# The end of a kernel's first stage, put in another order: two Tanh together, value roundings between tile copies, four PSUM banks for the turned values

## The chip, the cores and the metric

The kernel runs on all 8 cores of one Trainium2 chip (two dies of four cores). Every core runs the same program on its own share of the tokens; nothing is exchanged between cores. The metric is the device time of one launch in microseconds, set by the slowest core. Lower is better.

## The reference, cut to what matters

Two transformer layers run over x (32 x 64 tokens of 256) with a context of the same shape. The first layer is a cross attention whose queries, keys, values and probabilities are rounded to integers, and then a feed-forward net with ternary weights:

```python
q = (x @ Wq + bq).reshape(1, B * N, H, hd)
kv = (cond @ Wkv + bkv).reshape(1, -1, 2, H, hd)
q, k = _fq_sym(q, axis=-1), _fq_sym(k, axis=-1)   # a step per row and head
v = _fq_sym(v, axis=2)                            # a step per column, over all 2048 tokens
...
s = jnp.mean(jnp.abs(w))                          # of each of w1, w2, w3
wq = jnp.round(jnp.tanh(w / (s + EPS))) * jnp.arctanh(s)
```

`_fq_sym` takes s = max|x| / 127 along its axis and returns round(x / s) * s. The second layer (attention with rotary positions and a window, then a gated net) is not touched by the change.

## The kernel before, in words

The program is a row of blocks. Inside a block each engine runs its own list of instructions in the order in which they are written, and semaphores are the only tie between engines; a barrier over all engines ends a block. The first block, `l0_keys_values`, makes keys, values and queries for the first layer. Then `l0_attention` runs 32 rounds (16 heads, 2 query tiles) over all 2048 context tokens; then come projection and feed-forward, and the second layer.

The first block handles the context in four groups of 512 tokens. For each group TensorE makes keys into `ps_k` (two PSUM banks), VectorE finds each head's largest absolute value, rounds to int8 and writes the rounded keys back as float (`keys`, lines 557 to 570). Each float is cut into three bf16 parts: ScalarE writes the first two (`high`, `mid`), GpSimd takes differences (lines 527 and 529). TensorE turns the parts, tile by tile, into one of three PSUM banks `ps_t` (line 394), and VectorE and ScalarE copy the turned tiles to `kT` or `qT` in alternation: even tiles by VectorE (line 579), odd ones by ScalarE (line 457). Tile i reuses the bank of tile i - 3, so TensorE waits for that copy. Tiles 0 to 3 are key group 0, 4 to 7 group 1, 8 to 11 the queries, 12 to 15 group 2 and 16 to 19 group 3.

The values are made with channels on partitions, 512 tokens at a time (`values`, line 373), and ScalarE moves them to `vT` (line 452), which has two halves of channels (index 0 and 1). VectorE finds each channel's largest value in four pieces (`largest_values`, line 574), then the step `v_step` (line 624) and its inverse (line 625). Rounding is two passes: multiply and add a large constant, then subtract it. For half 1 VectorE does both (lines 626, 627). For half 0 ScalarE does the first (line 509) and VectorE the second (line 630). At the end TensorE turns the rounded values (line 406), eight blocks to a bank, into two banks `ps_v` in alternation, and VectorE (line 634) and ScalarE (line 514) copy them to `v_int`.

Beside this the block prepares the three feed-forward weights. ScalarE sums their absolute values, TensorE adds them up over partitions into a part of one of the tile banks (`ps_sum`), VectorE makes mean, inverse and two more levels (`weight_levels`, lines 588 to 595), and ScalarE runs one Tanh of 128 x 2048 for each weight (`cut_weights`, line 468). The results are first read in the attention stage.

The change is in the lists of the engines near the end of this block. ScalarE's before, from the first Tanh on, is lines 497 to 515; VectorE's is lines 612 to 634.

Of the kernel before, what the change touches and what calls it, by code (L numbers as in the profile page):

```python
# [13 lines left out]
ACT = mybir.ActivationFunctionType  # L14
# [34 lines left out]
def need(eng, sem, n):  # L49

    if n > 0:
        eng.wait_ge(sem, n)
# [169 lines left out]
def l0_keys_values(k):  # L222
# [35 lines left out]
    mean = k.sb("w_mean", [P, NW])  # L258
# [7 lines left out]
    ps_small = k.ps("ps_small", [P, 512])  # L266
    kamax, kstep, qamax, qstep = [ps_small[:, n * GT * H0:n * GT * H0 + m] for n, m in enumerate((GT * H0, GT * H0, NT * H0, NT * H0))]
# [12 lines left out]
    (v_made, vT_ready, v_steps, v_rounded, v16_ready, v_turned, v_by_vec, v_by_act) = k.sems(  # L280
        "v", "made vT_ready steps rounded v16_ready turned by_vec by_act")
# [19 lines left out]
    with nc.Block() as block:  # L301
# [25 lines left out]
        def _(pe):  # L327
# [69 lines left out]
            def turn_values():  # L397
                pe.wait_ge(v16_ready, KB)
                per = 1024 // D
                for n in range(2 * TURNS // per):  # L400
                    need(pe, (v_by_vec, v_by_act)[n % 2], n // 2)
                    turned = ps_v[n % 2][:].bitcast(BF16).rearrange("p (i c n) -> p i c n", i=per, c=KB)
                    for i in range(per):
                        m, r = divmod(n * per + i, 2)
                        for c in range(KB):
                            last = pe.transpose(turned[:, i, c, :], vT16[:, c, m * 2 * P + r:(m + 1) * 2 * P:2], k.ident16[:])
                    last.then_inc(v_turned, 1)
# [28 lines left out]
        def _(act):  # L436
# [29 lines left out]
            def cut_weights(j):  # L466
                act.wait_ge(winv_ready, 1)
                act.activation(k.tern8[:, j], w123[:, j], ACT.Tanh, scale=winv[:, j:j + 1]).then_inc(k.tern8_ready, 1)
# [28 lines left out]
            cut_weights(0)  # L497
            high(2)
# [8 lines left out]
            cut_weights(1)  # L507
# [4 lines left out]

            act.wait_ge(v_turned, 2)
            act.activation(flat(k.v_int[:, 2:4]), ps_v[1][:].bitcast(BF16), ACT.Copy).then_inc(v_by_act, 1)
            cut_weights(2)

# [26 lines left out]
        def _(vec):  # L543
# [37 lines left out]
            def move_group(g):  # L581
                move_tiles(GROUP_TILES[g], GROUP_TILES[g] + GT)

            def weight_levels():

                link = vec_chain(k, vec)
                vec.wait_ge(totalled, 1)
                link(vec.tensor_scalar(mean[:], ps_sum, 1.0 / (FF * D), None, ALU.mult))
                vec.sem_inc(sum_read, 1)
                link(vec.tensor_scalar(winv[:], mean[:], 1e-8, None, ALU.add))  # L590
                vec.reciprocal(winv[:], winv[:]).then_inc(winv_ready, 1)
                link(vec.tensor_scalar(plus[:], mean[:], 1.0, None, ALU.add))
                link(vec.tensor_scalar(minus[:], mean[:], -1.0, 1.0, ALU.mult, ALU.add))
                link(vec.reciprocal(minus[:], minus[:]))
                vec.tensor_tensor(k.ratio[:], plus[:], minus[:], ALU.mult)
# [19 lines left out]
            largest_values(0)  # L615
            largest_values(1)
            move_tiles(QUERY_TILES, QUERY_TILES + 2 * NT)
            largest_values(2)
# [7 lines left out]
            link(vec.tensor_scalar(vT[:, 1, :], vT[:, 1, :], vinv[:, 1:2], ROUNDER, ALU.mult, ALU.add))  # L626
            vec.tensor_scalar(vT16[:, 1, :], vT[:, 1, :], ROUNDER, None, ALU.subtract).then_inc(v16_ready, 1)
            move_group(2)
            vec.wait_ge(v_rounded, 1)
            vec.tensor_scalar(vT16[:, 0, :], vT[:, 0, :], ROUNDER, None, ALU.subtract).then_inc(v16_ready, 1)  # L630
            move_group(3)
            for n in (0, 2, 3):
                vec.wait_ge(v_turned, n + 1)
                vec.tensor_copy(flat(k.v_int[:, 2 * n:2 * n + 2]), ps_v[n % 2][:].bitcast(BF16)).then_inc(v_by_vec, 1)
# [1264 lines left out]
```

## Time and profile before

| what | us |
|---|---|
| median of 3 runs | 274.76 (274.54 to 276.6) |
| the profiled execution | 275.73 |
| its span, slowest core (core 0) | 274.0 |
| spans of the 8 cores | 269.6 to 274.0 |

| stretch of core 0, us | TensorE busy | VectorE | ScalarE | GpSimd |
|---|---|---|---|---|
| 0 to 38.7, first stage to the last keys | 30.56 | 23.31 | 19.71 | 16.10 |
| 38.7 to 66.4, its end | 20.54 | 22.28 | 22.78 | 8.53 |
| 66.4 to 160, attention | 65.54 | 90.29 | 86.44 | 71.16 |
| 160 to 210, projection and feed-forward | 33.97 | 41.85 | 23.70 | 32.60 |
| 210 to 274, second layer | 56.23 | 42.49 | 20.63 | 35.87 |

The profile is one execution, and its page and trace show the slowest core. The span runs from the first instruction to the last; the execution's own time is 1.73 us longer. Busy time counts an engine's own instructions, not its waits. In the timeline an instruction may start a little before the end of the one in front of it on the same engine. The granted clock is the share of full speed (2.4 GHz) that TensorE was given.

### The profile page before, as it was taken

The page shows a single profiled execution, that of the slowest core. Times are in us where ns is not written, and L with a number is a line of the kernel's source. Part 1 is how long each engine was busy: PE and PEld are TensorE (multiplying, and loading weights), DVE is VectorE, ACT ScalarE, POOL GpSimd, SP SyncE. Part 2 cuts the span into 40 slices and gives each one's busy share as a digit, 9 for nine tenths or more (in the row PEclk, how much of TensorE's full clock was granted, in tenths as well). Part 3 has the DMA queues.
Part 4 walks back from the last instruction along what each step waited for, and adds up shares of the span by engine and source line. Part 5 has one row for each costly group of instructions (what it writes and reads, how often), then busy time and mean ns, then how long its engine had stood idle before and what let it go on. Part 6 is the DMA issues. An engine that isn't in the chain of part 4 may idle for free. (4 is left out here: it accounts for less than half of the span.)

```text
span 274.0 us, 5030 instructions; the slowest of 8 cores (269.6 to 274.0 us)
## 1 busy us (share of the span) xinstructions
PE 206.8 (76%) x1945; PEld 137.5 (50%) x1945; DVE 220.2 (80%) x445; ACT 173.3 (63%) x207; POOL 164.2 (60%) x115
## 2 busy tenths in 40 slices
PE   3589998846559766776676598765648999798795
PEld 3465685544225443343343475522426889464474
DVE  1668589795998999999999967959997449847685
ACT  3307859879698999999989952695511153444410
POOL 7006536601356887997996759587493995797000
PEclk9999999979997999999999977997995799999999
DMA  3999200000999950000000003000000000000001
GB/s 85 279 263 320 51 1 0 2 0 26 136 140 257 244 221 7 2 0 2 0 2 1 4 2 115 0 2 0 0 0 4 0 0 5 0 0 2 0 0 38
DMA packets 9908, 15.15 MB, mean 55 GB/s; under 512 B 1341, under 2 KB 7549, under 8 KB 9662
## 3 DMA queue, kind: packets, MB, share of 16 engines
q1 hardware_dynamic: 7550, 13.28, 17.0%
q0 software_dynamic: 2336, 1.57, 4.8%
q8 instruction: 15, 0.25, 0.4%
q14 instruction: 7, 0.06, 0.1%
HBM read 16.16 MB, written 0.26 MB: 60 GB/s over the span
## 5 line engine op out<-in xcount | busy, mean ns | idle before, releaser
L1020 DVE TENSOR_SCALAR_CACHE_REDUCE neg_scores<-ps_s,neg_q_step 128x1024 f32<-128x1024 f32 x64 | 80.2, 1280 | 2.7 <-PE ps_s L967 2.7
L1088 POOL TENSOR_SCALAR probsT<-words 128x2048 bf16<-128x2048 uint8 x31 | 58.5, 1897 | 21.1 <-ACT words L943 13.2
L1049 ACT ACTIVATE probs<-neg_scores,exp_bias 128x2048 uint8<-128x2048 f32 x32 | 63.8, 1996 | 2.5 <-DVE exp_bias L1025 2.5
L967 PE MATMUL ps_s<-kT,qT 128*128 128x512 bf16 x128 | 36.1, 387 | 7.1 <-DVE neg_scores L1020 5.2
L977 PE MATMUL ps_w<-ident,probs 128*128 128x128 bf16 x244 | 19.3, 223 | 17.2 <-DVE words L941 10.0
L977 PEld LDWEIGHTS ps_w<-ident,probs 128*128 128x128 bf16 x244 | 14.9, 99 | 30.1 <-issue 25.9
L527 POOL TENSOR_TENSOR rest<-kf,parts 128x1024 f32<-128x1024 f32 x4 | 8.5, 2128 | 23.7 <-ACT parts L442 23.7
L943 ACT ACTIVATE words<-ps_w 128x1024 uint16<-128x1024 uint16 x20 | 20.3, 1016 | 3.2 <-PE ps_w L977 3.2
L342 PE MATMUL ps_k<-w_qkv,condT 128*128 128x256 f32 x64 | 18.1, 417 | 4.8 <-DMA condT<-in_condT 4.6
L674 POOL TENSOR_TENSOR g_hat<-g_w,g_inv 128x1024 bf16<-128x1024 bf16 x6 | 11.4, 1901 | 16.6 <-issue 9.5
L991 PE MATMUL ps_o<-v_int,probsT 128*128 128x16 bf16 x512 | 17.7, 170 | 4.3 <-POOL probsT L1088 2.3
L967 PEld LDWEIGHTS ps_s<-kT,qT 128*128 128x128 bf16 x128 | 9.1, 97 | 20.5 <-DVE neg_scores L1020 15.4
L991 PEld LDWEIGHTS ps_o<-v_int,probsT 128*128 128x128 bf16 x512 | 16.2, 97 | 5.2 <-POOL probsT L1088 3.0
L342 PEld LDWEIGHTS ps_k<-w_qkv,condT 128*128 128x128 f32 x64 | 12.1, 210 | 9.1 <-DMA w_qkv<-in_W_k 4.8
L373 PE MATMUL ps_v<-condT,w_qkv 128*128 128x512 f32 x32 | 14.5, 595 | 0.0
L684 POOL TENSOR_TENSOR g_hat<-g_hat,g_w 128x1024 bf16<-128x1024 bf16 x6 | 13.6, 2266 | 0.4
L685 POOL TENSOR_TENSOR g_w<-g_w,g_hat 128x1024 bf16<-128x1024 bf16 x6 | 13.5, 2242 | 0.5
L394 PE MATMUL ps_t<-ident,parts 128*128 128x128 bf16 x128 | 9.4, 240 | 5.5 <-DVE kT L579 4.5
L394 PEld LDWEIGHTS ps_t<-ident,parts 128*128 128x128 bf16 x128 | 8.7, 109 | 6.8 <-DVE kT L579 4.9
L1491 ACT ACTIVATE a_qn<-ps_aq 128x512 f32<-128x512 f32 x4 | 2.4, 597 | 15.0 <-PE ps_aq L1691 15.0
L677 POOL TENSOR_TENSOR g_hat<-g_hat,g_scale 128x1024 bf16<-128x1024 bf16 x6 | 11.4, 1899 | 0.5
L529 POOL TENSOR_TENSOR parts<-rest,parts 128x1024 bf16<-128x1024 f32 x4 | 8.5, 2131 | 5.2 <-ACT parts L446 5.2
(296 smaller groups left out, 506.6 us busy)
## 6 DMA issues: line engine op xcount, KB each, us to landing
w_o<-in_W_oH SPq DMA_DIRECT2D x1, 2048.0 KB, 24.0
condT<-in_condT SPq DMA_DIRECT2D x3, 512.0 KB, 9.7
w<-in_L_ffn_w1T SPq DMA_DIRECT2D x1, 1024.0 KB, 13.4
w<-in_L_ffn_w2T SPq DMA_DIRECT2D x1, 1024.0 KB, 14.8
w<-in_L_ffn_w3T SPq DMA_DIRECT2D x1, 1024.0 KB, 18.1
g_w<-in_L_ffn_w_gate_up POOLq DMA_DIRECT2D x1, 1024.0 KB, 15.0
uqT<-in_W_uqT SPq DMA_DIRECT2D x1, 768.0 KB, 13.7
wqr<-in_W_qr_twice SPq DMA_DIRECT2D x1, 768.0 KB, 19.6
```

The lines of the kernel that those rows point to most:

```text
L342: pe.matmul(ps_k[:, i, :], condT[:, b, tok], w[:, b, D:2 * D], start=(b == 0), stop=False)
L373: last = pe.matmul(ps_v[n % 2][:], w[:, b, 2 * D + c * P:2 * D + (c + 1) * P], condT[:, b, j * 512:(j + 1) * 512], start=(b == 0), stop=(b ...
L394: last = pe.transpose(ps_t[i % TURNED][:, a, :], rows[:, a, :], k.ident16[:])
L684: link(pool.tensor_tensor(hat, hat, w, ALU.subtract))
L685: pool.tensor_tensor(w, w, hat, ALU.add).then_inc(k.g_made, 1)
L943: eng.activation(to, source, ACT.Copy).then_inc(words_by_act, 1)
L967: last = pe.matmul(ps_s[m % SLOTS][:, j * 512:(j + 1) * 512], k.qT[:, t, h % 2, h // 2, :], k.kT[:, h // 2, cols], start=True, stop=True)
L977: last = pe.transpose(to, rows[:, b * P:(b + 1) * P], k.ident16[:])
L991: last = pe.matmul(k.ps_o[:, n * HD0:(n + 1) * HD0], probsT[:, n % BUFS, b, r, :], k.v_int[:, b, r, h * HD0:(h + 1) * HD0], start=(b + r = ...
L1020: vec.tensor_scalar(neg[:, n % NEGS, c * HALF:(c + 1) * HALF], ps_s[m % SLOTS][:], k.neg_q_step[:, t, h:h + 1], None, ALU.mult, ALU.min, a ...
L1049: act.activation(probs[:, n % BUFS, :], neg[:, n % NEGS, :], ACT.Exp, bias=bias[:, n % BUFS:n % BUFS + 1], scale=-1.0, accum_out=k.expsum[ ...
L1088: pool.tensor_scalar(probsT[:, n % BUFS], flat(words[:, n % WORD_BUFS]).bitcast(U8).rearrange("p (b n r) -> p b r n", r=2, n=P), 1.0, 0.0, ...
```

## The change

It touches only the first block; line numbers below are those of the kernel before.

- The second Tanh (`cut_weights(1)`) moves from behind the query tiles to right behind the first one. The third goes in front of ScalarE's copy of turned values, which becomes its last instruction.
- `weight_levels` reads the sum in PSUM three times and no longer makes a `mean` in SBUF: the inverse is one operation and a reciprocal. The semaphore that frees the bank is raised a few operations later.
- VectorE finds three largest values ahead of the query tiles, not two.
- VectorE's roundings are put between its copies of tiles: first pass on half 1, tile 12, second pass, tiles 14 and 16, the pass on half 0, tile 18. The second pass waits on a semaphore for the first.
- The turned values go to four banks, the two of `ps_v` and the two of `ps_k`, so TensorE does not wait for copies between them. VectorE copies three banks, ScalarE the last.

```diff
+    v_banks = [bank.bitcast(BF16) for bank in (ps_v[0][:], ps_v[1][:], flat(ps_k[:, 0:2]), flat(ps_k[:, 2:4]))]
...
                 pe.wait_ge(v16_ready, KB)
+                pe.wait_ge(k_read, NG)
                 per = 1024 // D
                 for n in range(2 * TURNS // per):
-                    need(pe, (v_by_vec, v_by_act)[n % 2], n // 2)
-                    turned = ps_v[n % 2][:].bitcast(BF16).rearrange("p (i c n) -> p i c n", i=per, c=KB)
+                    turned = v_banks[n].rearrange("p (i c n) -> p i c n", i=per, c=KB)
...
             cut_weights(0)
+            cut_weights(1)
             high(2)
...
             move_tiles(QUERY_TILES, QUERY_TILES + 2 * NT)
-            cut_weights(1)
             act.wait_ge(v_steps, NV + 3)
...
-            act.wait_ge(v_turned, 2)
-            act.activation(flat(k.v_int[:, 2:4]), ps_v[1][:].bitcast(BF16), ACT.Copy).then_inc(v_by_act, 1)
             cut_weights(2)
+            act.wait_ge(v_turned, 4)
+            act.activation(flat(k.v_int[:, 6:8]), v_banks[3], ACT.Copy)
...
-                link(vec.tensor_scalar(mean[:], ps_sum, 1.0 / (FF * D), None, ALU.mult))
+                link(vec.tensor_scalar(winv[:], ps_sum, 1.0 / (FF * D), 1e-8, ALU.mult, ALU.add))
+                vec.reciprocal(winv[:], winv[:]).then_inc(winv_ready, 1)
+                vec.tensor_scalar(plus[:], ps_sum, 1.0 / (FF * D), 1.0, ALU.mult, ALU.add)
+                link(vec.tensor_scalar(minus[:], ps_sum, -1.0 / (FF * D), 1.0, ALU.mult, ALU.add))
                 vec.sem_inc(sum_read, 1)
-                link(vec.tensor_scalar(winv[:], mean[:], 1e-8, None, ALU.add))
-                vec.reciprocal(winv[:], winv[:]).then_inc(winv_ready, 1)
-                link(vec.tensor_scalar(plus[:], mean[:], 1.0, None, ALU.add))
-                link(vec.tensor_scalar(minus[:], mean[:], -1.0, 1.0, ALU.mult, ALU.add))
...
-            largest_values(0)
-            largest_values(1)
+            for j in range(3):
+                largest_values(j)
             move_tiles(QUERY_TILES, QUERY_TILES + 2 * NT)
-            largest_values(2)
             largest_values(3)
...
-            link(vec.tensor_scalar(vT[:, 1, :], vT[:, 1, :], vinv[:, 1:2], ROUNDER, ALU.mult, ALU.add))
+            first = GROUP_TILES[2]
+            vec.tensor_scalar(vT[:, 1, :], vT[:, 1, :], vinv[:, 1:2], ROUNDER, ALU.mult, ALU.add).then_inc(v_by_vec, 1)
+            move_tiles(first, first + 2)
+            vec.wait_ge(v_by_vec, 1)
             vec.tensor_scalar(vT16[:, 1, :], vT[:, 1, :], ROUNDER, None, ALU.subtract).then_inc(v16_ready, 1)
-            move_group(2)
+            move_tiles(first + 2, first + 6)
             vec.wait_ge(v_rounded, 1)
             vec.tensor_scalar(vT16[:, 0, :], vT[:, 0, :], ROUNDER, None, ALU.subtract).then_inc(v16_ready, 1)
-            move_group(3)
-            for n in (0, 2, 3):
+            move_tiles(first + 6, first + 8)
+            for n in range(3):
                 vec.wait_ge(v_turned, n + 1)
-                vec.tensor_copy(flat(k.v_int[:, 2 * n:2 * n + 2]), ps_v[n % 2][:].bitcast(BF16)).then_inc(v_by_vec, 1)
+                vec.tensor_copy(flat(k.v_int[:, 2 * n:2 * n + 2]), v_banks[n])
```

VectorE's list at the end of the first block, before, from the first two maxima to the last tile copies (`vmax` are the maxima, `qT` and `kT` the turned tiles, `vT` both the values and their rounded copy):

```order
L574 TENSOR_REDUCE vmax<-vT 128x2 [waits v_vT_ready] x2
L579 COPY qT<-ps_t 128x1024 [waits tile_turned] x2
L574 TENSOR_REDUCE vmax<-vT 128x2 [waits v_vT_ready] x2
L623 TENSOR_REDUCE vmax<-vmax 128x2 [waits v_steps]
L624 TENSOR_SCALAR v_step<-vmax 128x2 [waits v_steps]
L625 RECIPROCAL vinv<-v_step 128x2 [waits v_steps]
L626 TENSOR_SCALAR vT<-vT,vinv 128x2048 [waits v_steps]
L627 TENSOR_SCALAR vT<-vT 128x2048 [waits v_steps]
L579 COPY kT<-ps_t 128x8x128 [waits tile_turned] x2
L630 TENSOR_SCALAR vT<-vT 128x2048 [waits v_rounded]
L579 COPY kT<-ps_t 128x8x128 [waits tile_turned] x2
```

The same place on VectorE in the changed kernel, whose line numbers are 1 to 3 lower here:

```order
L573 TENSOR_REDUCE vmax<-vT 128x2 [waits v_vT_ready] x3
L578 COPY qT<-ps_t 128x1024 [waits tile_turned] x2
L573 TENSOR_REDUCE vmax<-vT 128x2 [waits v_vT_ready]
L620 TENSOR_REDUCE vmax<-vmax 128x2 [waits v_steps]
L621 TENSOR_SCALAR v_step<-vmax 128x2 [waits v_steps]
L622 RECIPROCAL vinv<-v_step 128x2 [waits v_steps]
L624 TENSOR_SCALAR vT<-vT,vinv 128x2048 [waits v_steps]
L578 COPY kT<-ps_t 128x8x128 [waits tile_turned]
L627 TENSOR_SCALAR vT<-vT 128x2048 [waits v_by_vec]
L578 COPY kT<-ps_t 128x8x128 [waits tile_turned] x2
L630 TENSOR_SCALAR vT<-vT 128x2048 [waits v_rounded]
L578 COPY kT<-ps_t 128x8x128 [waits tile_turned]
```

One maximum has gone ahead of the two query copies, and the three passes over the values now have tile copies between them.

ScalarE's list in the same stretch, as the difference from before to the change (`parts` is `mid(3)`, `tern` a Tanh, `vT` the rounding of half 0, `v_int` the copy of turned values):

```order
 L446 ACTIVATE parts<-rest 128x32x2x16
 L457 ACTIVATE qT<-ps_t 128x1024 x2
-L468 ACTIVATE tern<-w,w_inv 128x2048
 L509 ACTIVATE vT<-vT,consts,vinv 128x2048
 L457 ACTIVATE kT<-ps_t 128x8x128 x4
-L514 ACTIVATE v_int<-ps_v 128x1024
 L468 ACTIVATE tern<-w,w_inv 128x2048
+L514 ACTIVATE v_int<-ps_k 128x1024
```

The Tanh in front of the rounding is gone from here (it stands behind the first one, much earlier), and the copy of turned values has moved behind the last Tanh.

## Rows read from the trace of the kernel before

**Rows 1.** Timeline, core 0, end of the first stage: start, length, engine, line; idle before.
```profile
52.44 1.92 ACT L457 ACTIVATE qT<-ps_t 128x1024 bf16<-128x1024 bf16 x2
52.61 2.13 POOL L529 TENSOR_TENSOR parts<-rest,parts 128x1024 bf16<-128x1024 f32 x1 [1.17 <-ACT parts L446]
...
54.24 2.00 ACT L468 ACTIVATE tern<-w,w_inv 128x2048 int8<-128x2048 f32 x1
...
55.21 0.17 DVE L624 TENSOR_SCALAR v_step<-vmax 128x2 f32<-128x2 f32 x1
...
55.61 1.29 DVE L626 TENSOR_SCALAR vT<-vT,vinv 128x2048 f32<-128x2048 f32 x1
56.14 2.09 ACT L509 ACTIVATE vT<-vT,consts,vinv 128x2048 f32<-128x2048 f32 x1
56.94 1.23 DVE L627 TENSOR_SCALAR vT<-vT 128x2048 bf16<-128x2048 f32 x1
58.08 1.28 DVE L579 COPY kT<-ps_t 128x1024 bf16<-128x1024 bf16 x2
...
58.82 3.81 PE L394 MATMUL ps_t<-ident,parts 128*128 128x128 bf16 x40 [3.73 <-DVE kT L579]
...
59.89 1.02 ACT L457 ACTIVATE kT<-ps_t 128x1024 bf16<-128x1024 bf16 x1 [0.75 <-PE ps_t L394]
...
62.47 1.06 PE L406 MATMUL ps_v<-ident,vT 128*128 128x128 bf16 x16
...
63.59 1.02 ACT L514 ACTIVATE v_int<-ps_v 128x1024 bf16<-128x1024 bf16 x1
...
64.49 2.00 ACT L468 ACTIVATE tern<-w,w_inv 128x2048 int8<-128x2048 f32 x1
...
66.76 1.28 ACT L1053 ACT_TABLE_LOAD   x1 [0.27 <-PEq L301]
```

**Rows 2.** Timeline, attention's last spreading on core 0, then its first and last on core 1.
```profile
160.06 1.23 DVE L1040 CAST probsT<-ps_w 128x1024 bf16<-128x1024 uint8 x1 [1.02 <-PE ps_s L977]
...
68.00 1.28 ACT L1053 ACT_TABLE_LOAD   x1 [0.27 <-PEq L301]
...
161.29 1.23 DVE L1040 CAST probsT<-ps_w 128x1024 bf16<-128x1024 uint8 x1 [1.01 <-PE ps_s L977]
```

**Rows 3.** Timeline, VectorE of core 0 around the query copies.
```profile
51.14 0.69 DVE L579 COPY qT<-ps_t 128x1024 bf16<-128x1024 bf16 x1 [1.80 <-PE ps_t L394]
...
52.64 2.34 DVE L574 TENSOR_REDUCE vmax<-vT 128x2 f32<-128x1024 f32 x2
```

**Rows 4.** Timeline, core 0, the weight levels and what stands behind the first Tanh.
```profile
36.49 0.17 DVE L590 TENSOR_SCALAR w_inv<-w_mean 128x3 f32<-128x3 f32 x1
36.57 2.14 POOL L529 TENSOR_TENSOR parts<-rest,parts 128x1024 bf16<-128x1024 f32 x1 [1.75 <-ACT parts L446]
...
36.96 1.78 DVE L592 TENSOR_SCALAR w_plus<-w_mean 128x3 f32<-128x3 f32 x1
...
39.55 0.69 DVE L579 COPY kT<-ps_t 128x1024 bf16<-128x1024 bf16 x1 [0.21 <-PE ps_t L394]
...
40.96 1.06 ACT L442 ACTIVATE parts<-kf 128x1024 bf16<-128x1024 f32 x1 [2.05 <-PE ps_t L394]
```

**Rows 5.** TensorE, core 0: windows (length, busy, granted clock, DMA), then timeline.
```profile
58.50:59.00 0.50, 0.18 (x2) 0.50 0.00 0
...
82.50:83.00 0.50, 0.50 (x17) 0.50 1.02 261
...
79.86 0.61 PE L977 MATMUL ps_w<-ident,probs 128*128 128x128 bf16 x8 [0.48 <-ACT words L943]
82.41 0.59 PE L991 MATMUL ps_o<-v_int,probsT 128*128 128x16 bf16 x16 [1.95 <-ACT kvT L832]
```

**Rows 6.** Timeline, TensorE, the start of the second attention on core 0, then core 1.
```profile
210.31 3.75 PE L1687 MATMUL ps_aq<-qc,wqr 96*128 96x256 f32 x8 [0.76 <-PEq L1166]
...
211.13 1.97 PE L1687 MATMUL ps_aq<-qc,wqr 96*128 96x256 f32 x8 [0.76 <-PEq L1166]
```

More of the change, by code:

```diff
@@ L257, in l0_keys_values @@
     asum = k.sb("w_asum", [P, NW])
-    mean = k.sb("w_mean", [P, NW])
     winv = k.sb("w_inv", [P, NW])
@@ L279, in l0_keys_values @@
     tile_turned, tile_by_vec, tile_by_act = k.sems("tile", "turned by_vec by_act")
-    (v_made, vT_ready, v_steps, v_rounded, v16_ready, v_turned, v_by_vec, v_by_act) = k.sems(
-        "v", "made vT_ready steps rounded v16_ready turned by_vec by_act")
+    (v_made, vT_ready, v_steps, v_rounded, v16_ready, v_turned, v_by_vec) = k.sems(
+        "v", "made vT_ready steps rounded v16_ready turned by_vec")
     abs_ready, totalled, sum_read, winv_ready = k.sems("w", "abs_ready totalled sum_read inv_ready")
```

## The prediction

> **What bounds the kernel now.** I read three views in this order: busy time by stage, the timeline around the end of the first stage, and the same stretch engine by engine. By stage no engine is full at the end of the first stage, so its length is a chain that changes engines. The chain of the whole kernel that the profile follows back begins only at 210 us and says nothing on this stage, so I read the stage's end from its own timeline [rows 1].
>
> There ScalarE comes last. It runs a Tanh at 54.24, then the rounding of the first value half from 56.14, four copies of turned tiles, its copy of turned values at 63.59, and a Tanh that starts at 64.49 and ends at 66.49. The next stage's first ScalarE work comes 0.27 us later, at 66.76. TensorE in turn waits for VectorE: it sat idle for 3.73 us before 58.82, because the tile bank it needed was not copied out until VectorE had done two passes over the values (55.61 and 56.94) and then one copy at 58.08.
>
> Does a shorter first stage shorten the kernel? The attention stage takes the same time whenever it begins. On core 0 it goes from the table load at 66.76 to VectorE's last spreading at 160.06, which is 93.30 us; on core 1 from 68.00 to 161.29, which is 93.29 [rows 1, 2]. Core 1 comes 1.24 us later at the start and 1.23 us later at the end. So I carry what the first stage gains through attention in full.
>
> **The change, part by part.**
>
> *Third maximum ahead of the query tiles.* VectorE waits 1.80 us for TensorE before the first query copy at 51.14, and two maxima take 2.34, one 1.17 [rows 3]. The third one fits into that wait and costs nothing; if the wait were shorter than 1.17 us, the query copies would slip by the rest. Behind the query copies one maximum is left instead of two, so the step of the values (55.21, line 624) is due 1.17 us earlier, at 54.04.
>
> It does not get all of that. From 52.61 GpSimd runs a subtraction of 2.13 us, until 54.74 [rows 1]. The kernel shows once what such a small VectorE operation does beside it: `w_plus`, 3 columns from SBUF to SBUF, took 1.78 us where the same form took 0.17 just before, and it ended at 38.74, as GpSimd's subtraction of 36.57 ended at 38.71 [rows 4]. Line 624 is the same form: SBUF to SBUF, two constants. So I let it end at 54.77 and the large rounding start at 55.00 (it starts 0.23 after the end of line 624 today), which is 0.61 us earlier than 55.61, not 1.17. The bounds are 1.17 (not held) and 0.61 (held). I take the held one, since the row is the same form on the same pair of engines.
>
> The Trainium skill ("Advanced Engine Details and Errata", VectorE Performance Modes, Mode Summary) says the same in general: VectorE's second SBUF port is shared with GpSimd, so an operation in a two-port mode, with source and destination in SBUF, and GpSimd's block each other. The trace agrees with its 1.78 against 0.17 us. By this rule the gain of the moved maximum is halved; without it the end would come 0.56 us earlier still.
>
> *Weight levels.* `w_plus` and `w_minus` now read PSUM and one dependent step goes. By the row above this frees 1.6 us of VectorE, but VectorE then waits for TensorE's first tile anyway, at 39.55 [rows 4]. I cost it at nothing. The level's reciprocal comes some 0.3 us earlier, which the next part uses.
>
> *Two Tanh together.* One Tanh takes 2.00 us and a following one starts 0.1 before its end. The first would start near 36.6, the second ends near 40.5. ScalarE then goes on with `high(2)`, which waits for TensorE until 40.96 after an idle time of 2.05 us [rows 4]. The second Tanh lies in that wait with 0.45 us to spare: nothing. If that cover is gone, each 0.1 us moves `high(2)`, GpSimd's two subtractions behind it and ScalarE's first tile copies. In exchange the Tanh at 54.24 is gone from in front of the rounding. ScalarE is free at 54.36, after the query copies of 52.44, and the rounding now waits for the step of the values: it starts at 55.00, not 56.14. That is 1.14 us.
>
> *Value roundings between tile moves, from 55.00 on.* VectorE: first pass 1.29, until 56.29; copy of tile 12 (0.69, starting 0.09 before that end), until 56.89; second pass 1.23, until 58.03; copy of tile 14 until 58.63. ScalarE: rounding 2.09, until 57.09; tile 13 until 58.02; tile 15 until 58.96. TensorE gets its bank for tile 15 at 56.94 instead of 58.82, and tile 16 follows at 58.07, when tile 13 has been copied. Nothing else is queued behind VectorE's new wait on its own first pass: the pass is over before the copy is.
>
> Now the clock. In the profiled execution the granted clock is at its lower level (0.50, 1.2 GHz) in 58.50:59.00, after those 3.73 us of idle TensorE [rows 5]. Eight transposes take 0.61 at the full level; the ones from 58.82 took until 59.89, when ScalarE's copy could start: 1.07. After the change TensorE is idle 1.9 us, busy 0.6, idle 0.5. The nearest place is 78 to 82 us: eight transposes at 79.86, then 1.95 idle, and the clock is at 0.50 in 82.50:83.00 too. So I take it that the clock still falls near 58.4.
>
> At the low level tiles 16 to 19 end at about 58.9, 59.7, 60.6 and 61.4. VectorE copies tile 16 until 59.56, makes its last pass of 1.22 until 60.7 and copies tile 18 until 61.4. ScalarE copies tile 17 from 59.75 until 60.76 and tile 19 from 61.47 until 62.49. Then the last Tanh (2.00) from 62.40 until 64.40, and its copy of turned values (1.02) until 65.3.
>
> *Value turns in four banks.* The 32 transposes have no wait between them any more. They start at 61.3 and end by 63.7 with the clock up again as it was at 62.47 (16 in 1.06). VectorE's three copies end by 64.1, before ScalarE. The two waits they lose stood beside the last Tanh, so this part is worth what it lets ScalarE do: its value copy no longer holds up the Tanh and a turned bank. No price of its own.
>
> **The sum.** ScalarE ends at 65.3 instead of 66.49: 1.2 us, of which 1.14 is its earlier rounding. The profiled execution took 275.73 us (span 274.0 and 1.73 around it) and would take 274.5. It was one of the longer ones; the median of the runs is 274.76, and from it I forecast 273.5.
>
> Bounds: at the full clock tile 19 is turned at 60.35 and ScalarE ends at 64.2, a gain of 2.3. With no wait at all ScalarE needs 8.6 us from 55.00 (2.09, four times 1.02, 2.00 and 1.02 less overlaps of 0.1), so 63.6 and a gain of 2.9. From the other side, if the clock stayed low through the value turns, the 32 would take some 3.6 us (eight in 1.07 alone, a little less when they follow one another), the last bank would be there at 64.9 and ScalarE would end at 65.9, a gain of 0.6.
>
> **The rivals.**
>
> *The clock does not fall.* For it: TensorE's gap of 3.73 us is split in two. Against it: the clock fell at 82 us after a shorter gap with a burst in front [rows 5]. It gives the gain of 2.3, so 272.5; with line 624 not held, up to 2.9, so 271.9.
>
> *No gain: the end only changes its last step.* ScalarE keeps all its work, and its value copy is now the last one, behind the Tanh. If `high(2)` slips, or the turns run at the low clock, 0.6 us or less is left: 274.2 to 274.8. For it: the margin of 0.45 us is small. Against it: the wait it lies in ends by TensorE, whose order there is unchanged.
>
> *Slower: the low clock moves to the start of the second attention.* On core 0 the first eight matmuls of line 1687 ran at half the clock and took 3.75 us from 210.31; on core 1 they took 1.97 [rows 6]. That is 1.8 us on the slowest core, and only where a period of low clock lies over them. Everything behind the first stage moves by 1.2 us against these periods. If the median execution, which I take to have been without it, now pays this on its slowest core, the time is 274.76 - 1.2 + 1.8 = 275.4; it decides as soon as that core pays more than 1.2. Against it: one core of two shown pays it now, so the move can as well take it away.
>
> **How the numbers follow.** Forecast (gain 1.2, own range 273.0 to 274.1): 0.50. Clock stays up or line 624 is not held (271.9 to 272.9): 0.22. Little or no gain (274.2 to 274.8): 0.13. Slower by the later clock (275.0 to 276.0): 0.15. The range of 271.9 to 275.2 leaves out most of the last case and what lies below the second. One per cent is 2.75 us, about what a measurement of this kernel can tell from no change. Only the low end of the second case passes it, with some of the runs' own spread (274.54 to 276.6): faster 0.10, slower 0.03, within 0.87.
>
> **What would show each step.** In the profile of the changed kernel the step of the values (its line 621, 624 before) should take about 0.7 us and end with GpSimd's subtraction near 54.77; if it takes 0.17, the hold is wrong. ScalarE's rounding should follow it at once, with no Tanh in front. `high(2)` should still start near 40.96. TensorE's idle time before tile 15 should be 1.9, not 3.7 us, and the granted clock there says which of the first two cases holds. ScalarE's copy of the last bank should end the stage 9 to 10.5 us after the step. The prediction is wrong if that end moves by less than 0.6 or more than 2.9 us, or if attention no longer takes 93.3 us.

## The result, and the profile after

The changed kernel takes 273.9 us (median) where the kernel before, run beside it, takes 276.11: a ratio of 0.9912 with an interval of 0.9882 to 0.9941, so 1.6 to 3.3 us less. The forecast was 1.2 us less. The time is that of the slowest of eight cores and carries the runs' spread, so three more measures are used below. The **stretch** of a core is the time from ScalarE's small Tanh ahead of the weights (line 496 in both kernels) to the next stage's first table load (line 1053): it holds everything that the change moves, except the weight levels. **Behind** is a core's span from that table load on. The **mean span** is the mean of all eight cores over all undisturbed executions; it is 271.84 us before (87 executions) and 268.90 after (15). An execution counts as undisturbed when neither die is slowed as a whole and its time is within 1.5% of the kernel's fastest.

In the two profiled executions the stretch fell from 30.90 to 28.76 us on the mean core. What lies behind went from 203.8 to 204.2.

The end of the first stage on core 1, the slowest core of the changed kernel's profile, in the timeline (start, length, engine, line; idle before). Its times run 0.26 us later than those of core 0 before [rows 1, 3, 4]; that is read from ScalarE's start on `high(2)` (line 442), which did not move on any core but one: 4.56 us after the small Tanh before and after.

```profile
36.65 0.19 ACT L496 ACTIVATE tanh_preload<-bias_v 128x2 f32<-128x2 f32 x1
36.73 0.13 DVE L589 TENSOR_SCALAR w_plus<-ps_t 128x3 f32<-128x3 f32 x1
36.83 2.14 POOL L528 TENSOR_TENSOR parts<-rest,parts 128x1024 bf16<-128x1024 f32 x1 [1.76 <-ACT parts L446]
36.84 3.90 ACT L468 ACTIVATE tern<-w,w_inv 128x2048 int8<-128x2048 f32 x2
37.09 0.17 DVE L592 RECIPROCAL w_minus<-w_minus 128x3 f32<-128x3 f32 x1 [0.17 <-DVE w_minus L590]
37.30 1.69 DVE L593 TENSOR_TENSOR w_ratio<-w_plus,w_minus 128x3 f32<-128x3 f32 x1
41.21 1.06 ACT L442 ACTIVATE parts<-kf 128x1024 bf16<-128x1024 f32 x1 [0.48 <-PE ps_t L394]
...
51.39 0.69 DVE L578 COPY qT<-ps_t 128x1024 bf16<-128x1024 bf16 x1 [0.68 <-PE ps_t L394]
52.87 2.13 POOL L528 TENSOR_TENSOR parts<-rest,parts 128x1024 bf16<-128x1024 f32 x1 [1.17 <-ACT parts L446]
54.14 0.16 DVE L620 TENSOR_REDUCE vmax<-vmax 128x2 f32<-128x8 f32 x1
54.34 0.69 DVE L621 TENSOR_SCALAR v_step<-vmax 128x2 f32<-128x2 f32 x1
55.26 2.10 ACT L509 ACTIVATE vT<-vT,consts,vinv 128x2048 f32<-128x2048 f32 x1 [0.64 <-DVE vinv L622]
57.20 0.62 PE L394 MATMUL ps_t<-ident,parts 128*128 128x128 bf16 x8 [1.85 <-DVE kT L578]
58.41 2.97 PE L394 MATMUL ps_t<-ident,parts 128*128 128x128 bf16 x32 [0.58 <-ACT kT L457]
61.41 1.02 ACT L457 ACTIVATE kT<-ps_t 128x1024 bf16<-128x1024 bf16 x1 [0.68 <-PE ps_t L394]
62.33 2.00 ACT L468 ACTIVATE tern<-w,w_inv 128x2048 int8<-128x2048 f32 x1
64.23 1.02 ACT L514 ACTIVATE v_int<-ps_k 128x1024 bf16<-128x1024 bf16 x1
65.50 1.28 ACT L1053 ACT_TABLE_LOAD   x1 [0.26 <-PEq L301]
...
158.35 1.22 DVE L1040 CAST probsT<-ps_w 128x1024 bf16<-128x1024 uint8 x1 [1.01 <-PE ps_s L977]
163.93 0.35 DVE L1233 RECIPROCAL share<-expsum 128x32 f32<-128x32 f32 x1 [1.14 <-PEq L958]
```

Read it against the rows of before, with the 0.26 taken off. The two Tanh stand in one row (3.90 us), and 0.48 of the 2.05 us wait is left before `high(2)`. The third maximum has gone into VectorE's wait for the query tiles: 0.68 is left of 1.80 [rows 3]. The step of the values takes 0.69 us and ends at 54.77, where GpSimd's subtraction ends at 54.74. Two small operations from SBUF inside such a subtraction were not held: the reduction just before the step (0.16 us) and a reciprocal of the weight levels (0.17). ScalarE's rounding starts at 55.00 (before: 56.14). TensorE waits 1.85 us before tile 15, not 3.73. ScalarE's last instruction is the value copy, which ends at 65.25, less 0.26 is 64.99; before it was the Tanh at 66.49.

The granted clock on the same core (windows of TensorE: length, busy time and count, granted clock, then DMA share and rate):

```profile
58.50:59.00 0.50, 0.50 (x9) 1.00 0.00 0
59.00:59.50 0.50, 0.50 (x10) 0.80 0.00 0
59.50:60.00 0.50, 0.50 (x8) 0.50 0.00 0
...
62.00:63.00 1.00, 1.00 (x15) 0.64 0.08 16
63.00:64.00 1.00, 0.86 (x16) 1.00 0.00 0
```

It still falls to its lower level, as in [rows 5], though a little later. But other cores of the same execution show other things. On core 3 it never falls, and the last 32 transposes (tiles 16 to 19) take 2.04 us, not 2.97:

```profile
57.01 0.62 PE L394 MATMUL ps_t<-ident,parts 128*128 128x128 bf16 x8 [1.85 <-DVE kT L578]
58.21 2.04 PE L394 MATMUL ps_t<-ident,parts 128*128 128x128 bf16 x32 [0.59 <-ACT kT L457]
```

And before, the low clock that lasted 3.4 us on core 0 lasted twice as long on cores 2, 6 and 7. Core 2 of the kernel before, in windows:

```profile
57.00:57.50 0.50, 0.00 (x0) 0.62 0.00 0
...
61.00:62.00 1.00, 1.00 (x13) 0.50 0.00 0
62.00:63.00 1.00, 1.00 (x12) 0.50 0.00 0
63.00:64.00 1.00, 1.00 (x12) 0.53 0.00 0
64.00:65.00 1.00, 0.76 (x10) 1.00 0.00 0
```

Those three cores had a stretch of 31.73 to 31.79 us, the other five 30.24 to 30.57.

### The profile page after: what moved, and what is told of

It is laid out like the page before. It is cut to its first block and busy times, and to the rows that moved or that the text cites. A ratio compares the mean times of both kernels' runs of the same rounds, so it can differ in the third digit from the quotient of the medians.

```text
span 272.5 us, 5030 instructions; the slowest of 8 cores (266.8 to 272.5 us)
## 1 busy us (share of the span) xinstructions
PE 208.8 (77%) x1945; PEld 138.5 (51%) x1945; DVE 218.5 (80%) x444; ACT 173.5 (64%) x207; POOL 164.6 (60%) x115
## 5 line engine op out<-in xcount | busy, mean ns | idle before, releaser
L342 PE MATMUL ps_k<-w_qkv,condT 128*128 128x256 f32 x64 | 18.8, 430 | 4.4 <-DMA condT<-in_condT 4.2
L561 DVE TENSOR_REDUCE ps_small<-ps_k 128x64 f32<-128x1024 f32 x4 | 4.9, 1230 | 8.2 <-PE ps_k L329 8.2
```

What stands on the lines that cost most here:

```text
L342: pe.matmul(ps_k[:, i, :], condT[:, b, tok], w[:, b, D:2 * D], start=(b == 0), stop=False)
```

## The experiments

All twelve measured against the kernel before on the same chip. Stretch and behind are means over the cores of one profiled execution, the mean span is over all undisturbed ones. The runs were made on more than one chip: beside e1 to e4 the kernel before has a mean span of 271.91 us, beside e5 to e8 271.59 and beside e9 to e12 271.94, so rows of different groups compare to some 0.3 us.

| kernel | stretch | behind | mean span | ratio to before (interval) |
|---|---|---|---|---|
| before | 30.90 | 203.8 | 271.84 | 1 |
| changed | 28.76 | 204.2 | 268.90 | 0.9912 (0.9882 to 0.9941) |
| e1, third maximum back | 29.74 | 203.5 | 270.30 | 0.9955 (0.9924 to 0.9986) |
| e2, second Tanh back | 30.53 | 205.7 | 272.47 | 1.0018 (0.9990 to 1.0047) |
| e3, roundings back | 29.82 | 204.0 | 270.06 | 0.9952 (0.9923 to 0.9980) |
| e4, two banks | 29.27 | 204.7 | 269.61 | 0.9931 (0.9884 to 0.9978) |
| e5, step read from PSUM | 28.08 | 203.4 | 268.58 | 0.9895 (0.9858 to 0.9932) |
| e6, gap filled | 27.77 | 204.2 | 269.50 | 0.9962 (0.9933 to 0.9990) |
| e7, before, gap filled | 29.08 | 204.8 | 269.42 | 0.9883 (0.9839 to 0.9926) |
| e8, e5 and e6 and all copies on VectorE | 27.17 | 205.7 | 268.99 | 0.9900 (0.9866 to 0.9934) |
| e9, changed, a copy more | 29.64 | 206.1 | 271.18 | 0.9981 (0.9949 to 1.0014) |
| e10, e6, a copy more | 28.85 | 203.3 | 268.91 | 0.9919 (0.9877 to 0.9962) |
| e11, e6, two copies more | 29.77 | 203.0 | 271.07 | 0.9963 (0.9932 to 0.9994) |
| e12, before, a copy more | 31.54 | 205.3 | 273.38 | 1.0051 (1.0025 to 1.0077) |

### One part undone at a time: e1 to e4

**e1.** The third maximum behind the query copies again:

```diff
-            for j in range(3):
+            for j in range(2):
                 largest_values(j)
             move_tiles(QUERY_TILES, QUERY_TILES + 2 * NT)
+            largest_values(2)
             largest_values(3)
```

> The change with one part undone: the third maximum stands behind the query copies again. I read the stretch on ScalarE from the small Tanh that loads the table (line 496) to the next stage's table load; it is 30.2 to 31.8 us on the 8 cores before (mean 30.9) and 27.2 to 29.4 with the change (mean 28.8). My theory: GpSimd's subtraction holds the step of the values, so the moved maximum is worth 0.6 and not 1.2 us. Here the step must take 0.17 us again, its inverse must end 0.6 us later than in the change (19.2 instead of 18.6 us after the small Tanh), and the mean stretch is 29.4. Rival 1, no hold: 1.2 us later, mean 30.0. Rival 2, ScalarE's own work sets the end and the step has slack: no change, 28.8.

The step takes 0.17 us again, and its inverse ends 19.17 us after the small Tanh, not 18.58: 0.59 later. The move of a maximum of 1.17 us is worth 0.6 in front of the step, because GpSimd's subtraction ends there; the stretch of 29.74, 0.3 more than expected, is 0.6 above that of the changed kernel's cores with one period of low clock (mean 29.15). That agrees with the hold.

**e2.** The second Tanh behind the query tiles again:

```diff
             cut_weights(0)
-            cut_weights(1)
             high(2)
...
             move_tiles(QUERY_TILES, QUERY_TILES + 2 * NT)
+            cut_weights(1)
             act.wait_ge(v_steps, NV + 3)
```

> The change with one part undone: the second Tanh stands in front of ScalarE's rounding again. My theory: the pair of Tanh costs nothing at its new place, because ScalarE waits for TensorE there, and at the old place it delays the rounding by 1.1 us. So the high part of group 2 must start at the same time as in the change (4.56 us after the small Tanh), the rounding 1.1 us later, and the mean stretch is 29.9. Rival: the pair delays what is behind it, so that part now starts earlier by up to 0.5 us and the stretch grows by less than 0.6, to 29.3 or less.

`high(2)` starts at 4.56 as in the changed kernel, so the second Tanh cost nothing where it was put; the rounding starts at 19.74, not 18.61: 1.13 us, where 1.14 was predicted. The stretch of 30.53 is 0.6 longer than expected. On three cores the low clock lasts longer (6.8 us), but that makes only 0.1 of it: the other five have 30.42. The expectation was counted from a mean of 28.76, which holds two cores without a late period; beside the changed kernel's six with one period (29.15) those five are 1.27 longer. This part is worth the most: without it the kernel is not shown to be faster than before, though its stretch is still 0.4 us shorter.

**e3.** Each group of tiles and each pass in the order of before:

```diff
-            move_tiles(first, first + 2)
             vec.wait_ge(v_by_vec, 1)
             vec.tensor_scalar(vT16[:, 1, :], ...
-            move_tiles(first + 2, first + 6)
+            move_group(2)
...
-            move_tiles(first + 6, first + 8)
+            move_group(3)
```

> The change with one part undone: VectorE's two passes over half 1 follow each other and the tile copies come behind them. My theory: TensorE then waits 3.1 us instead of 1.85 for the bank of tile 15, tile 15 comes 1.2 us later and so does ScalarE's end: mean stretch 29.9, and the granted clock is at its lower level in it on all 8 cores. Rival: VectorE has the same work in another order, ScalarE is the one that is late, and nothing changes: 28.8, with the lower clock as often as in the change (on 6 of 8 cores).

As expected: TensorE's gap is 3.12 us, the clock falls on all eight cores, the stretch is 29.82. Beside the changed kernel's cores with one period (29.15) that is 0.7 us; the rest of the 1.1 lies in the two cores that had no late period in the changed kernel.

**e4.** Two banks in alternation, with the waits that go with them, and ScalarE's copy ahead of the last Tanh:

```diff
+                    need(pe, (v_moved, v_by_act)[n % 2], n // 2)
-                    turned = v_banks[n].rearrange(...
+                    turned = v_banks[n % 2].rearrange(...
```

> The change with one part undone: the turned values go to two banks again, TensorE waits for two copies, and ScalarE copies bank 1 ahead of its last Tanh. My theory: no price of its own, since TensorE's waits stood beside the last Tanh; ScalarE's end moves by 0 to 0.4 us (it now waits a little for bank 1 before the Tanh), mean stretch 28.8 to 29.2. Rival: the two waits and the Tanh behind the copy are what cost the end, 0.8 us or more: 29.6.

The stretch is 0.5 us longer on the mean core, a little above the 0 to 0.4 expected and below the rival's 0.8 (29.45 to 29.55 with a period of low clock, 28.57 without; the changed kernel has 29.15 and 27.94 for the same). ScalarE's chain shows why, on core 3, where the clock did not fall:

```profile
61.54 1.94 ACT L458 ACTIVATE kT<-ps_t 128x1024 bf16<-128x1024 bf16 x2 [0.41 <-PE ps_t L394]
63.99 1.02 ACT L514 ACTIVATE v_int<-ps_v 128x1024 bf16<-128x1024 bf16 x1 [0.51 <-PE ps_v L407]
64.91 1.99 ACT L469 ACTIVATE tern<-w,w_inv 128x2048 int8<-128x2048 f32 x1
```

The copy waits 0.51 us for TensorE in front of the Tanh. With four banks the Tanh stands there and the wait is gone: the part has a price of its own.

### The hold and the gap taken away: e5 to e8

**e5.** The maxima are put together in PSUM, so the step reads PSUM:

```diff
-    vmax = k.sb("vmax", [P, KB])
+    vmax = ps_small[:, 256:256 + KB]
```

> The change, and the largest value of a channel goes to PSUM instead of SBUF, so that the step of the values reads PSUM beside GpSimd's subtraction. My theory, that the subtraction holds a VectorE operation whose source and destination lie in SBUF: the step takes 0.17 to 0.25 us instead of 0.69, its inverse ends 18.05 us after the small Tanh instead of 18.6, ScalarE's rounding starts as much earlier, and the first large pass, again SBUF to SBUF, is held instead: it takes about 1.5 us and not 1.28. The stretch from the small Tanh to the table load is 0.3 to 0.5 us shorter than in the change at the same granted clock (28.6 to 28.9 where the clock was lower once). Rival: the step is slow for another reason (its place behind a small reduce), then it still takes 0.69 and nothing moves.

Timeline of core 1, VectorE and then GpSimd:

```profile
53.77 0.17 DVE L620 TENSOR_REDUCE ps_small<-vmax 128x2 f32<-128x8 f32 x1
53.97 0.16 DVE L621 TENSOR_SCALAR v_step<-ps_small 128x2 f32<-128x2 f32 x1
...
54.37 1.34 DVE L624 TENSOR_SCALAR vT<-vT,vinv 128x2048 f32<-128x2048 f32 x1
...
52.48 2.13 POOL L528 TENSOR_TENSOR parts<-rest,parts 128x1024 bf16<-128x1024 f32 x1 [1.17 <-ACT parts L446]
```

The step now runs in 0.16 us in the middle of GpSimd's subtraction (52.48 to 54.61), and the rounding starts 0.53 earlier than in the changed kernel. So what held it was the SBUF source. One size was wrong: the first large pass takes 1.34 us here (1.34 to 1.37 on the eight cores) and not 1.5. It is held all the same: it starts 0.24 to 0.29 us ahead of the subtraction's end, and on every core it ends 1.08 to 1.10 us after it. Of its own 1.28 us some 0.2 thus pass beside the subtraction, as do 0.14 of the step's 0.17 where that is held; the expectation took this at nothing. The stretch is some 0.5 us shorter at the same clock (27.47 against 27.94 without a low period). The whole kernel's 0.9895 is not told apart from 0.9912.

**e6 and e7.** TensorE turns the identity into a bank of `ps_k` that nothing reads any more, 28 and 7 times in its two gaps (e6), or 58 times in the one gap of the kernel before (e7).

```diff
                     if i == GROUP_TILES[2] + 3:
+                        pe.wait_ge(k_read, NG)
+                        keep_warm(pe, ps_k[:, 0, 0:P], k.ident16[:], k.ident16[:], 28)
+                    if i == GROUP_TILES[3]:
+                        keep_warm(pe, ps_k[:, 0, 0:P], k.ident16[:], k.ident16[:], 7)
```

> The change, and TensorE turns 28 blocks that nobody reads in its wait for tile 12's copy, and 7 more ahead of tile 16. My theory: the lower granted clock in the last tiles comes from TensorE's idle 1.85 us, and it costs 1.2 us. So the clock stays at its full level there on all 8 cores, and the stretch from the small Tanh to the table load is 27.9 us on all 8, as on the one core of the change that had the same start and no lower clock (27.94), against a mean of 28.8. Rival: the matmuls get in the way of tiles 15 and 16, or the copies set the end and not the clock: 28.5 or more.

> The kernel before, with 58 such turns in TensorE's wait of 3.73 us ahead of tile 15. My theory: the lower clock costs the kernel before 0.7 us on five cores and 2.1 on the three where it lasted twice as long; the stretch becomes 29.6 us on all 8 cores, against 30.2 to 31.8 (mean 30.9). So some 1.3 of the change's 2.1 us per core could be had from the clock alone, and the order of the work is worth 1.7 at the full clock (29.6 to 27.9). Rival: the lower clock is a by-product, the end is set by ScalarE's chain of Tanh, rounding and copies: 30.2 or more.

In both the first stage does what was expected. In e6 the gap is 0.29 us, the clock falls on no core and six cores have a stretch of 27.93 to 27.95 (the other two, where `high(2)` came earlier, 27.2 to 27.3). In e7 it falls only within 0.4 us of the table load on four cores and not there at all on the others; five cores have 29.50, and the three where `high(2)` came earlier 27.3 to 29.3. In e7 the time follows: the stretch is 1.8 us shorter than before, the mean span some 2 us, the ratio 0.9883, no worse than that of the whole change. In e6 it does not: it is 1.0 us shorter than the changed kernel in the stretch and no faster as a whole: 275.06 us, a ratio of 0.9962 against 0.9912, though their intervals overlap a little. The cores of e6 show where it goes. Cores 0 and 3 run the same instructions with stretches of 27.95 and 27.93. The table load and the start of the next stage (line 1238) on core 0, then on core 3:

```profile
63.46 1.28 ACT L1058 ACT_TABLE_LOAD   x1 [0.26 <-PEq L301]
...
159.93 0.35 DVE L1238 RECIPROCAL share<-expsum 128x32 f32<-128x32 f32 x1 [0.64 <-PEq L963]
...
64.16 1.28 ACT L1058 ACT_TABLE_LOAD   x1 [0.26 <-PEq L301]
...
163.02 0.35 DVE L1238 RECIPROCAL share<-expsum 128x32 f32<-128x32 f32 x1 [1.14 <-PEq L963]
```

Between the two rows lie 96.47 us on core 0 and 98.86 on core 3. TensorE's windows, core 0 and then core 3:

```profile
154.00:156.00 2.00, 2.00 (x31) 0.51 0.04 8
156.00:157.00 1.00, 1.00 (x22) 1.00 0.00 0
...
154.00:156.00 2.00, 1.43 (x26) 0.50 0.00 0
156.00:158.00 2.00, 2.00 (x31) 0.50 0.04 8
158.00:160.00 2.00, 2.00 (x5) 0.50 0.00 0
...
168.00:170.00 2.00, 2.00 (x6) 0.50 0.57 126
170.00:171.00 1.00, 1.00 (x4) 0.51 0.13 33
171.00:172.00 1.00, 1.00 (x13) 1.00 0.00 0
```

Both cores drop to the lower level near the end of attention, core 0 some 89.1 us after its table load and core 3 some 89.8. On core 0 the clock is back by 156; on core 3 it stays down for 17.1 us, over the end of attention and the start of the projection. Four of the eight cores of e6 have this long period and end at 270.4 to 271.2; the four without it end at 265.0 to 267.2:

```profile
core 0: 265.2 us, clock 0.948
core 1: 267.1 us, clock 0.955
core 2: 271.2 us, clock 0.936
core 3: 270.7 us, clock 0.929
core 4: 270.9 us, clock 0.929
core 5: 270.4 us, clock 0.929
core 6: 267.2 us, clock 0.942
core 7: 265.0 us, clock 0.948
```

**e8.** e5 and e6 together, with all four value copies on VectorE:

> The change with the turns that keep TensorE busy, with the step read from PSUM, and with all four copies of turned values on VectorE, so that ScalarE ends with its Tanh. My theory, adding the parts: 27.9 less 0.4 for the step and 0.4 for the copy, a stretch of 27.1 us on all 8 cores, 1.7 less than the change's mean, and the time falls by as much on average, to a ratio of 0.985 against before. Rival: the parts stand beside each other and the slower of the two engines takes the gain back: 27.6 or more; or the later stages take it back by the clock, then the stretch is 27.1 and the time is not below the change's.

Every core has a stretch of 27.17, the shortest of all, with no low clock in it: 1.6 us less than the changed kernel. What lies behind is 1.5 us longer in its profile (205.7 against 204.2), three cores have the long period late in attention, and the ratio of 0.990 misses the 0.985 that was expected. It is the second rival that came in: a stretch of 27.1 and a time not shown below the changed kernel's.

### A delay alone: e9 to e12

After this the question was whether what lies behind really takes its time whenever it begins. A copy that nothing reads, put behind ScalarE's last instruction, delays it by 0.9 us, two by 1.8:

```diff
             act.activation(flat(k.v_int[:, 6:8]), v_banks[3], ACT.Copy)
+            act.activation(spare[:, 0], v_banks[3], ACT.Copy)
```

(In e12 it stands behind the last Tanh and reads rounded values in SBUF.) The lengths behind in these expectations count to the last engine instruction, some 2.1 us short of the span's end.

> The changed kernel with one more ScalarE copy of 1024 columns at the end of the first stage, into a buffer that nothing reads: about 1.02 us of pure delay between the first stage and attention. Theory of the prediction (what lies behind the first stage takes its time whenever it begins): 273.9 + 1.0 = 274.9, ratio to the kernel before 0.995; the mean span over all cores and undisturbed executions, 268.9 for the changed kernel, becomes 269.9. Rival (what lies behind, 199.3 to 206.0 us from one core to another so far, depends on where the low-clock periods fall relative to attention's start): the delay moves cores into other cases; by the cases seen so far the part behind grows by about 1.2 on the mean core, so mean span 271.1, median 275.5 to 276, ratio 0.997 to 1.0.

> The kernel with 35 unread transposes in TensorE's gap (median 275.06, mean span 269.5) and the same extra copy of 1.02 us behind its first stage. Prediction's theory: 275.06 + 1.0 = 276.1, mean span 270.5. Rival: without the copy half of the cores had a low-clock period of 17.1 us that began 89.3 to 89.8 us after attention's start and took 204.0 to 204.4 us from there to the end, the other half one of 3.4 us at 89.1 and took 199.6; 1.0 us later all of them should be of the second kind, so the part behind falls by 0.9 to 2.0 on the mean core: mean span 268.5 to 269.6 and a median of 272 to 273.5, with more work than before the copy.

> The same with two extra copies, about 2.0 us of delay. Prediction's theory: 275.06 + 2.0 = 277.1, mean span 271.5. Rival: the cores are moved past the favourable place, to where the part behind took 202 to 205 us: 0.3 to 2 us more than without a copy on the mean core, so mean span 271.8 to 273.5, median 276.5 to 278: the step from one copy to two costs 3 us or more, though the copy takes 1.02.

> The kernel before with one extra ScalarE copy of 1024 columns behind its last Tanh, into a buffer that nothing reads: about 1.0 us of delay. Prediction's theory: ratio 1.0037, mean span 271.75 + 1.0 = 272.75. Rival: four of eight cores had their late low-clock period 90.5 to 90.7 us into attention; 1.0 us earlier relative to it lies the place of the 17.1 us periods: the part behind grows by about 1.9 on the mean core, so mean span 274.6, ratio 1.008 to 1.012.

A copy of 1.02 us, which overlaps the one in front by 0.1, moved the mean span by +2.3 us on the changed kernel (e9), by -0.6 on e6 (e10), by +2.2 more with the second one (e11), and by +1.5 on the kernel before (e12). The error of each mean is about 0.2 to 0.3 us, so e9, e10 and e11 are none of them the 0.9 of a rigid remainder. (Taken from the kernel before beside each, e10 lies 0.9 below e6 and not 0.6.) The rival had the times of e9 (mean span 271.1 against 271.18, median 275.99, ratio 0.9981) and the mean span of e10 (268.9, within 268.5 to 269.6). It missed the rest: the median of e10 is 275.48 (274.0 over its undisturbed executions), not 272 to 273.5, since a single late core sets the time: in the profiled one core 7 has a span of 273.8 us, the other seven 266.6 to 270.1; e11 came out below the rival's range, and 0.4 below the 271.5 of the first theory, with a median of 275.36 where the two had 276.5 to 278 and 277.1; e12 lies between the two theories. The profiles show the 17.1 us period moving as the rival said: it lies on four cores of e6 and none of e10, on none of the kernel before and four of e12. That ties it to the start of attention, by one profile of each.

## Why the prediction was right or wrong

**Right, with its size: the hold.** The step takes 0.69 us and ends 0.03 us after GpSimd's subtraction, as forecast from `w_plus` [rows 4]. The forecast 54.77 is met to the hundredth on core 0's scale. On core 6, where the step comes earlier against the subtraction, it takes 1.69 us (52.87 to 54.56) and ends with it again (54.54). e5 removes the hold by the source alone. There the large pass, from SBUF to SBUF, is held in its place, by 0.06 us.

**Right: the two Tanh and the rounding.** The margin of 0.45 us held (0.48 left), and the rounding comes 1.13 us earlier; e2 undoes exactly that.

**Right: TensorE's gap, and the clock on most cores.** 1.85 us against 1.9, and on core 1 the clock still falls. The first rival, that it doesn't fall, was given 0.22 as if it held for the kernel; it holds for single cores (core 3).

**Wrong in size: the sum.** "ScalarE ends at 65.3 instead of 66.49: 1.2 us" is the gain of a core with one period of low clock before and after. For those it is right: 30.39 us on the mean of five cores before, 29.15 on six after, 1.24 less. But core 0 was taken for all. Three cores of eight had a double period before, and none did after; after, core 3 had no period and core 6 an early one. The mean gain in the stretch is 2.14 us. That the measured 273.9 lies so near the forecast 273.5 is luck: the forecast starts from 274.76, the median of three executions, where that of all twenty is 276.11, and takes off 1.2 us where 2.2 went.

**Wrong: "No price of its own" for the four banks.** e4 measures about 0.5 us. The wait that went was ScalarE's 0.51 in front of its copy, not only TensorE's waits beside the Tanh.

**Wrong, without harm: the weight levels.** `w_plus` is no longer held (0.13 us), but `w_ratio`, two operands from SBUF, now takes 1.69 in its place and ends at 38.99, when GpSimd ends at 38.97. The 1.6 us of VectorE were not freed. They lay in a wait, before and after. The earlier reciprocal came as forecast: the first Tanh starts 0.19 us behind the small one and not 0.51, which is most of the margin of the second. This part was not undone by itself.

**Wrong: "attention takes the same time whenever it begins."** Cores 0 and 1 of before agreed within 0.01 us because the same low clock lay in the same place on both. From the table load to the last spreading it is 92.85 us on core 1 after, and from there to the next stage 5.58; on core 0 before these were 93.30 and 3.93. Over all runs, one core's time from the table load to the next stage goes from 96.2 to 99.1 us, and all that lies behind from 201.3 to 208.3, with the same instructions. That the gain passed in full, on the mean core, was the outcome of one pair of kernels and not a rule: e6 and e8 gained 1.0 and 1.6 us more in the stretch and nothing in the time. Two cores that agree are one case when the same clock lies over both.

**The rival on the slower side** named the right mechanism, low clock moved to another place behind the first stage, and allowed that the move can take it away as well. Its place is paid too: in the changed kernel's profile the first eight matmuls of line 1687 take 3.75 us on cores 2, 3 and 6, where before only core 0 did, and 1.97 on the others. What it did not have is the end of attention, where core 1, the slowest, lost 1.7 us (5.58 against 3.93). e9 shows what such a move can cost: 2.3 us on the mean span for a delay of 0.9.

**What stays open.** The mean span fell by 2.9 us, the stretch by 2.1 and the profiled remainder rose by 0.4; which part of the time saved is the stretch, and which is luck of the clock's place, is not settled by one profile of each. Nor is there a rule here for where a given shift lands: e11 and e12 missed theirs, and core 6 of e6, which fell 89.8 us after its table load like core 3, was back after 3.4 us and not 17.1. None of e5, e7, e8 and e10 is told apart from the changed kernel by its interval, so no version is shown to beat it.

## What to carry to other kernels

A stage's gain need not pass on in full, not even on the mean of the cores: read the granted clock of every core before taking one as the pattern, and judge a change of one or two microseconds by the stage it touches and by the mean of all cores, beside the time of the slowest. A small `tensor_scalar` or `tensor_tensor` of VectorE from SBUF can wait for the end of a GpSimd operation when it falls beside one (a reduction and a reciprocal did not here); put its source in PSUM, or look what stands in its shadow. Edits at the end of a stage share one chain: each of the four parts was worth 0.5 to 1.8 us in the stretch when it alone was undone, 4.3 in sum, and the whole change 2.1. Work that nobody reads, put into the one gap of TensorE (e7), is not told apart from the whole change by its time: try the cheap rival too.

## What the runs showed of the hardware

A VectorE operation of 3 columns with two SBUF inputs is held like one with a single SBUF input and constants: 1.69 us for `w_ratio`, 0.69 and 1.69 for the step, each ending 0.02 to 0.03 us after GpSimd's subtraction, and 0.16 from PSUM beside the same subtraction. The Trainium skill ("SBUF — State Buffer", SBUF: two separate sides) says that the pair of ports that VectorE and GpSimd share is locked for a whole instruction by whichever starts first, and that VectorE wants it also with two SBUF inputs; the trace agrees in all three rows. Inside the same subtractions a reduction of 128x8 took 0.16 us from SBUF and a reciprocal of 128x3 took 0.17: neither was held.

On the cores of one execution the low clock (0.50 of full speed, 1.2 GHz) lasted 3.4 us or 6.8 after the same 3.7 us of idle TensorE (the kernel before), and 3.4 us or 17.1 late in the same attention, where it began 89.1 to 89.8 us after the table load (e6). The Trainium skill ("TensorE: Matmul & The Clock Gate", What's actually happening) says that what watches TensorE runs on its own and does not start again with a kernel; the differences between cores here agree with that, though no run here shows its inside.
